# Spreading the last two experts' outputs with one-hot matmuls, and moving the sums in eight chunks

### What is the reference?

```python
# xf: 2048 tokens x 256, normalized
scores = softmax(xf @ gate_w.T)
gate_vals, idx = top_k(scores, 6)
xe = xpad[buf]                                   # (64 experts, 128 places, 256), empty places read a spare row
h  = silu(xe @ w1[e].T) * (xe @ w3[e].T)         # 176 wide
ye = h @ w2[e].T                                 # (64, 128, 256)
routed = sum over the token's 6 choices of gate * ye[expert, place]
z  = silu(xf @ sw1.T) * (xf @ sw3.T) @ sw2.T     # shared expert
out = x + routed + z
```

### What was edited?

Experts 62 and 63 are no longer scattered. While experts 57 to 60 run, VectorE builds, for each of the two experts and each token tile, a 128x128 one-hot matrix from place to token (`slot_hot`). After the last down product TensorE multiplies these by the two experts' scaled rows into the eight PSUM banks, two tiles to a bank, and VectorE adds each bank to `X`. Each sum now takes 31 scatters (experts 0 to 61 in all), sum 0 is loaded first, and loads, adds and stores go in eight chunks of two tiles.

```diff
-            for i, A, adds in ((1, A1, E // 2 - 1), (0, A0, E // 2 + 1)):
+            for i, A, adds in ((0, A0, E // 2 - 1), (1, A1, E // 2 - 1)):
                 sp.wait_ge(added[i], 16 * adds)
-                for g in range(GROUPS):
-                    if i == 1 and g == GROUPS // 2:
-                        sp.wait_ge(last_add, 1)
-                    sp.dma_start(A[:, g * GB:(g + 1) * GB, :], acc_dram[i][...]).then_inc(a_in[i][g], 16)
-            for g in range(GROUPS):
-                sp.wait_ge(sum1, g + 1)
-                sp.dma_start(out[... g * GB:(g + 1) * GB ...], A0[:, g * GB:(g + 1) * GB, :])
+                for c in range(B // CHUNK):                       # CHUNK = 2, B = 16
+                    tiles = slice(c * CHUNK, (c + 1) * CHUNK)
+                    sp.dma_start(A[:, tiles, :], acc_dram[i][...]).then_inc(a_in[i][c], 16)
+            for c in range(B // CHUNK):
+                sp.wait_ge(sum1, c + 1)
+                sp.dma_start(out[... tiles ...], A1[:, tiles, :]).then_inc(s_out, 16)
...
 GpSimd, experts(b):
-                    add_rows(b, j)
+                    if not (last and j >= BLK - ON_CHIP):         # ON_CHIP = 2
+                        add_rows(b, j)
...
 VectorE:
+            def slots_of_tiles(c):
+                if c == 0:
+                    dve.wait_ge(e_down, E - 2 * BLK + SLOT_HOT_PLACES)
+                    for i in range(ON_CHIP):
+                        dve.tensor_tensor(token_in[:, i, :], slot_token[:, E - ON_CHIP + i:E - ON_CHIP + i + 1].to_broadcast([P, B]),
+                                          tile_base[:, :], ALU.subtract).then_inc(token_in_ready, 1)
+                dve.wait_ge(token_in_ready, ON_CHIP)
+                tiles = slice(c * GB, (c + 1) * GB)
+                for i in range(ON_CHIP):
+                    dve.tensor_tensor(slot_hot[:, i, tiles, :], iota_rk[:, :, 0].unsqueeze(1).to_broadcast([P, GB, P]),
+                                      token_in[:, i, tiles].unsqueeze(2).to_broadcast([P, GB, P]), ALU.is_equal
+                                      ).then_inc(slot_hot_ready, 1)
 experts(b):
+                    if 0 <= b * BLK + j - HOT_FROM < GROUPS:      # HOT_FROM = 57, GROUPS = 4
+                        slots_of_tiles(b * BLK + j - HOT_FROM)
...
-            for g, part in enumerate(parts):                      # 4 parts of 4 tiles
-                dve.wait_ge(a_in[1][g], 16)
-                dve.tensor_tensor(A1[:, part, :], A1[:, part, :], X[:, part, :], ALU.add)
-            for g, part in enumerate(parts):
-                dve.wait_ge(a_in[0][g], 16)
-                dve.tensor_tensor(A0[:, part, :], A0[:, part, :], A1[:, part, :], ALU.add).then_inc(sum1, 1)
+            for c, part in enumerate(parts):                      # 8 parts of 2 tiles
+                dve.wait_ge(tail_done, c + 1)
+                dve.tensor_tensor(X[:, part, :], X[:, part, :], bank[TAIL[c]][:, :], ALU.add).then_inc(tail_added, 1)
+            for c, part in enumerate(parts):
+                dve.wait_ge(a_in[0][c], 16)
+                dve.wait_ge(tail_added, c + 1)
+                dve.tensor_tensor(A0[:, part, :], A0[:, part, :], X[:, part, :], ALU.add).then_inc(sum0, 1)
+            for c, part in enumerate(parts):
+                dve.wait_ge(a_in[1][c], 16)
+                dve.wait_ge(sum0, c + 1)
+                dve.tensor_tensor(A1[:, part, :], A1[:, part, :], A0[:, part, :], ALU.add).then_inc(sum1, 1)
...
 TensorE, after the last down product:
+            pe.wait_ge(ye_ready, E)
+            pe.wait_ge(slot_hot_ready, ON_CHIP * GROUPS)
+            pe.wait_ge(z_added, B // 2)
+            for c in range(B // CHUNK):
+                for t in range(CHUNK):
+                    for i in range(ON_CHIP):
+                        last = pe.matmul(bank[TAIL[c]][:, t * L:(t + 1) * L], lhsT=slot_hot[:, i, c * CHUNK + t, :],
+                                         rhs=ye[:, (E - ON_CHIP + i) % YE_R, :], start=i == 0, stop=i == ON_CHIP - 1)
+                last.then_inc(tail_done, 1)
```

More of the change, by code:

```diff
@@ L58 @@
 SPREAD = 56
+CHUNK = 2
+ON_CHIP = 2
+HOT_FROM = 57
 def build(nc, x, ctxT, taps, dskip, gateT, wa, wb, sw13, sw2, out):
@@ L80, in build @@
         token1 = sb("token1", [P, B])
+        tile_base = sb("tile_base", [P, B])
+        token_in = sb("token_in", [P, ON_CHIP, B])
         spare = sb("spare", [P, 1])
@@ L147, in build @@
         SILU = T_flat[:, 2 * FM * FN:].rearrange("p (r c) -> p r c", c=FN)
+        slot_hot = w_sb[:, :, :].rearrange("p r c -> p (r c)")[:, 0:ON_CHIP * B * P].rearrange("p (i t c) -> p i t c", i=ON_CHIP, c=P)
+        SLOT_HOT_PLACES = -(-ON_CHIP * B * P // WA)
         A0 = kT[:, :, :, :].rearrange("p g a c -> p (g a c)").rearrange("p (t d) -> p t d", d=L)
@@ L156, in build @@
         ATT = [(G, U)] * (GROUPS - 1) + [Y[0:2]]
+        TAIL = (0, 1, 5, 6, 7, 2, 3, 4)
         LOGIT = TRB[:, 3 * P:3 * P + E]
@@ L171, in build @@
         xe_in = [sem(f"xe_in{i}") for i in range(XR)]
-        a_in = [[sem(f"routed_in{i}_{g}") for g in range(GROUPS)] for i in range(2)]
+        a_in = [[sem(f"routed_in{i}_{c}") for c in range(B // CHUNK)] for i in range(2)]
         s_out = sem("out_done")
@@ L200, in build @@
         added = [sem(f"added{i}") for i in range(2)]
-        last_add = sem("last_add_issued")
+        token_in_ready, slot_hot_ready, tail_done, tail_added = [sem(n) for n in (
+            "token_in_tile", "slot_hot_ready", "last_expert_spread", "last_expert_added")]
         sum0, sum1 = sem("sum0"), sem("sum1")
@@ L242, in tile_at @@
             return GB * g + d, d % GB
-        def sum_of(e, j):
-            return 0 if isinstance(e, int) and e == E - 1 else j % 2
         def pool_sums(n):
@@ L316, in _ @@
             sp.wait_ge(z_added, B // 2)
-            for i, A, adds in ((1, A1, E // 2 - 1), (0, A0, E // 2 + 1)):
+            for i, A, adds in ((0, A0, E // 2 - 1), (1, A1, E // 2 - 1)):
                 sp.wait_ge(added[i], 16 * adds)
-                for g in range(GROUPS):
-                    if i == 1 and g == GROUPS // 2:
-                        sp.wait_ge(last_add, 1)
-                    sp.dma_start(A[:, g * GB:(g + 1) * GB, :],
-                                 acc_dram[i][g * GB * P:(g + 1) * GB * P, :].rearrange("(t p) d -> p t d", p=P)
-                                 ).then_inc(a_in[i][g], 16)
-            for g in range(GROUPS):
-                sp.wait_ge(sum1, g + 1)
-                sp.dma_start(out.rearrange("b p d -> p b d")[:, g * GB:(g + 1) * GB, :],
-                             A0[:, g * GB:(g + 1) * GB, :]).then_inc(s_out, 16)
-            sp.wait_ge(s_out, 16 * GROUPS)
+                for c in range(B // CHUNK):
+                    tiles = slice(c * CHUNK, (c + 1) * CHUNK)
+                    sp.dma_start(A[:, tiles, :],
+                                 acc_dram[i][c * CHUNK * P:(c + 1) * CHUNK * P, :].rearrange("(t p) d -> p t d", p=P)
+                                 ).then_inc(a_in[i][c], 16)
+            for c in range(B // CHUNK):
+                sp.wait_ge(sum1, c + 1)
+                tiles = slice(c * CHUNK, (c + 1) * CHUNK)
+                sp.dma_start(out.rearrange("b p d -> p b d")[:, tiles, :], A1[:, tiles, :]).then_inc(s_out, 16)
+            sp.wait_ge(s_out, 16 * (B // CHUNK))
             sp.wait_ge(s_blank, 16)
@@ L358, in _ @@
             pool.iota(token1[:, :], pattern=[[P, B]], base=1, channel_multiplier=1,
+                      allow_small_or_imprecise_dtypes=True).then_inc(s_setup, 1)
+            pool.iota(tile_base[:, :], pattern=[[P, B]], base=0, channel_multiplier=0,
                       allow_small_or_imprecise_dtypes=True).then_inc(s_setup, 1)
@@ L470, in add_rows @@
                 pool.wait_ge(ye_ready, e + 1)
-                i = sum_of(e, j)
+                i = j % 2
                 if later(e, 2):
-                    pool.wait_ge(added[i], 16 * ((E // 2) if isinstance(e, int) and e == E - 1 else b * (BLK // 2) + j // 2))
+                    pool.wait_ge(added[i], 16 * (b * (BLK // 2) + j // 2))
                 pool.indirect_dma_start(
@@ L496, in _ @@
                 experts(b)
-            pool.sem_inc(last_add, 1)
         @block.vector
@@ L707, in _ @@
             group(0)
-            dve.wait_ge(s_setup, 8)
+            dve.wait_ge(s_setup, 9)
             for g in range(1, GROUPS):
@@ L790, in _ @@
             dve.wait_ge(z_added, B // 2)
-            parts = [slice(g * GB, (g + 1) * GB) for g in range(GROUPS)]
-            for g, part in enumerate(parts):
-                dve.wait_ge(a_in[1][g], 16)
-                dve.tensor_tensor(A1[:, part, :], A1[:, part, :], X[:, part, :], ALU.add).then_inc(sum0, 1)
-            for g, part in enumerate(parts):
-                dve.wait_ge(a_in[0][g], 16)
-                dve.wait_ge(sum0, g + 1)
-                dve.tensor_tensor(A0[:, part, :], A0[:, part, :], A1[:, part, :], ALU.add).then_inc(sum1, 1)
```

(9 more changed lines are left out.)

### What does the profiler show before the change?

The page is one execution under the profiler, slowest core; times in us unless marked ns, Lnnn a source line. Parts: engine busy times, 40 slices in busy tenths (PEclk is TensorE's granted clock), DMA queues, the critical chain, the costliest instruction groups (busy, mean ns, idle before and its releaser), DMA issues.

```text
span 427.7 us, 6628 instructions
## 1 busy us (share of the span) xinstructions
PE 341.1 (80%) x1786; PEld 261.5 (61%) x1786; DVE 240.4 (56%) x822; ACT 123.9 (29%) x361; POOL 301.3 (70%) x379
## 2 busy tenths in 40 slices
PE   0978686587777499949999999999999999999100
PEld 0867586576676365427776767877666687876000
DVE  5997969979989876813333343433333333343044
ACT  1243012122313359722232333223233222323000
POOL 9699899797586035675778788776887788877410
PEclk9999989989969679959999999999999999999655
DMA  8999950000000000025999999999999995555679
GB/s 274 392 385 368 344 180 22 6 29 15 13 14 21 20 28 28 26 65 132 228 251 259 268 240 260 251 232 250 238 242 249 230 240 130 82 88 72 86 224 339
DMA packets 42323, 72.93 MB, mean 170 GB/s; under 512 B 4912, under 2 KB 31024, under 8 KB 42160
## 3 DMA queue, kind: packets, MB, share of 16 engines
q1 hardware_dynamic: 30000, 55.21, 39.2%
q0 software_dynamic: 12288, 17.31, 22.8%
HBM read 55.19 MB, written 17.31 MB: 169 GB/s over the span
## 4 chain that ended last, share of the span: by engine, by line
PE 47%; DMA 13%; POOL 6%; issue 4%; DVE 3%; ACT 0%; SPq 0%; DVEq 0%; POOLq 0%; ACTq 0%
PE bank L1172 14%; PE bank L1061 9%; DMA routed_sum<-prod,slot_token 8%; PE bank L1191 5%; PE bank L1193 5%; PE bank L1079 5%; DMA qT<-token_rows,slot_token 3%; PE bank L1157 3%; POOL kv L378 2%; DMA kT<-routed_sum 2%; POOL routed_sum L475 1%; PE bank L1181 1%; PE bank L1182 1%; POOL qT L462 1%; DVE prod L528 1%
## 5 line engine op out<-in xcount | busy, mean ns | idle before, releaser
L475 POOL DMA_INDIRECT routed_sum<-prod,slot_token x64 | 101.4, 1585 | 35.9 <-DVE gate L740 10.0
L1172 PE MATMUL bank<-w_sb,xn 128*128 128x352 f32 x256 | 88.4, 469 | 0.3 <-ACT xn L924 0.3
L462 POOL DMA_INDIRECT qT<-token_rows,slot_token x64 | 67.9, 1060 | 20.2 <-issue 14.6
L378 POOL TENSOR_TENSOR kv<-kT 128x256 f32<-128x256 f32 (+1 forms) x128 | 63.4, 525 | 7.8 <-PE bank L985 7.8
L1172 PEld LDWEIGHTS bank<-w_sb,xn 128*128 128x128 f32 x256 | 49.5, 194 | 28.8 <-issue 13.2
L749 DVE TENSOR_TENSOR he<-ge,bank 128x176 f32<-128x176 f32 x64 | 21.6, 337 | 76.3 <-ACT ge L932 76.3
L983 PE MATMUL bank<-kv,T 128*128 128x192 f32 x128 | 38.0, 382 | 28.9 <-DVE prod L528 25.8
L932 ACT ACTIVATE ge<-bank 128x176 f32<-128x176 f32 x64 | 20.3, 317 | 133.3 <-PE bank L1172 133.3
L760 DVE TENSOR_SCALAR prod<-bank,gate 128x256 f32<-128x256 f32 x64 | 30.9, 484 | 49.5 <-PE bank L1193 33.3
L528 DVE TENSOR_TENSOR prod<-bank,qT 128x128 f32<-128x128 f32 (+1 forms) x192 | 51.2, 322 | 6.6 <-POOL o L399 3.5
L1061 PE MATMUL bank<-kT,sw_sb 128*128 128x512 f32 (+1 forms) x96 | 49.6, 622 | 0.0
(11 more groups left out here) (110 smaller groups left out, 558.0 us busy)
## 6 DMA issues: line engine op xcount, KB each, us to landing
w_sb<-in_wa SPq DMA_DIRECT2D x64, 480.0 KB, 5.0
routed_sum<-blank SPq DMA_DIRECT2D x2, 2176.0 KB, 19.4
wb_sb<-in_wb SPq DMA_DIRECT2D x64, 48.0 KB, 5.1
token_rows<-rows SPq DMA_DIRECT2D x16, 136.0 KB, 1.7
T<-in_taps SPq DMA_DIRECT2D x4, 512.0 KB, 7.2
T<-routed_sum SPq DMA_DIRECT2D x4, 512.0 KB, 5.3
kT<-routed_sum SPq DMA_DIRECT2D x4, 512.0 KB, 5.6
out<-kT SPq DMA_DIRECT2D x4, 512.0 KB, 4.2
```

The costliest lines, as they stand in the source:

```text
L378: last = pool.tensor_tensor(kv[:, h % KVR, :, part].rearrange("p a (i j) -> p a i j", i=HH2), ki.unsqueeze(3).to_broadcast([P, LB * GB, HH ...
L462: pool.indirect_dma_start(out=xe[:, s, :], out_offset=None, in_=xf_dram, in_offset=bass.IndirectOffsetOnAxis(ap=slot_token[:, e:e + 1], ax ...
L475: pool.indirect_dma_start(out=acc_dram[i], out_offset=bass.IndirectOffsetOnAxis(ap=slot_token[:, e:e + 1], axis=0), in_=ye[:, j % YE_R, :] ...
L1172: last = pe.matmul(HH[j % 2][:, 0:2 * FI], lhsT=xeT[:, j % 2, k, :], rhs=w_sb[:, r, k * 2 * FI:(k + 1) * 2 * FI], start=k == 0, stop=k == 1)
```

### What were the times without the change?

| | |
|---|---|
| device time, median of 3 | 427.46 us (426.33 to 428.78) |
| profiled execution: own time, span | 429.51 us, 427.7 us |
| PE busy | 341.1 us (80%) |
| DVE busy | 240.4 us (56%) |
| POOL busy | 301.3 us (70%) |
| scatters L475 x64 | 101.4 us, 1585 ns each |
| chain that ended last: DMA of the scatters | 8% of the span |
| chain that ended last: DMA kT<-routed_sum | 2% of the span |
| load of a sum's piece, 512 KB: issue to landing | 5.3 and 5.6 us |
| store of an output piece, 512 KB: issue to landing | 4.2 us |
| store of token_rows, 136 KB: issue to landing | 1.7 us |

### What was predicted before the run?

The scatter chain bound the end; its replacement is serial too: start 398.7, matmuls 13.8 plus 2.5 us at half clock to 415.0, adds 11.7 to 426.7, store 2.7, gaps 0.4, giving 429.8 us, range 425.0 to 434.0.

### Did it help?

| | before | after |
|---|---|---|
| device time, median (4 executions each) | 427.3 us | 432.65 us |
| lowest to highest | 426.33 to 428.78 us | 430.43 to 434.44 us |
| span of the profiled execution | 427.7 us | 432.7 us |
| scatters | 64 | 62 |
| from the start of expert 53's scatter to the end of the span | 49.7 us | 53.2 us |

What follows compares the result with a forecast made beforehand.

Steps and rivals of the forecast that it cites:

- the swap: In the tail, the scatters' gain is spent on matmuls and in-order adds: 429.8 us against 427.7 before.
- the scatters' chain: At the end before: scatters of experts 62 and 63 land at 406.2 and 413.6 us; the change removes both.
- the clock: TensorE in the spread: 4 to 6 us at half clock, 2.5 us lost.
- Matmuls and clock together: On TensorE: 32 matmuls, 13.8 us at full clock, plus 2.5 us lost to half clock, ending near 415.0.
- a time that the change leaves alone: Start of the spread: expert 63's rows scaled at 398.7 us, set by the ring of earlier scatters, unchanged.
- slack: One-hot builds on VectorE fit where scaled rows wait some 5 us for their scatter.
- The 17 operations behind the last matmul: VectorE's in-order queue at the end: 512 columns each, 0.69 us apiece, 11.7 us, ending at 426.7.
- The rest, from the last add to the end: After VectorE's last add: last 256 KB store about 2.7 us, plus 0.4 us for gaps.
- the strongest way to be faster: In the tail: clock stays full and short adds overlap at 0.6 us each, giving 425 us; faster 0.17.

Runs made afterwards that it cites:

- second comparison: The changed kernel itself, unaltered, measured once more against the kernel before, beside the adds in pairs: ratio 1.0055 (1.0016 to 1.0095), median 431.3 us.

### Why was the prediction right, and which of its steps missed?

The prediction was 429.8 us in a range of 425.0 to 434.0, with slower as the likeliest. The kernel took 432.65 us against 427.3, ratio 1.010 (1.0062 to 1.0138), and in a second comparison 1.0055 (1.0016 to 1.0095). It is slower, and what replaced the scatters ate their gain, as was said. But one term of the sum was put at nothing and was not, and others had the wrong size.

**The main cause.** Two chained scatters were swapped for work that is just as serial and a little longer. In the kernel before, 29.0 us pass from the moment when expert 63's rows are scaled (398.67 us) to the end (427.7). In the changed kernel 30.2 us pass (402.54 to 432.7): 16.0 us of matmuls, 10.3 us of adds that VectorE does in order behind the last of them, and 3.7 us until the last store is done. That swap alone costs 1.1 us. The other 2.3 us of what the tail lost come before it: expert 63's rows are scaled 2.3 us later in the tail than before, 1.6 us of it because the one-hot builds slow GpSimd's indirect DMAs. That the queue of adds set the end was shown by pairing the first two loops of adds, with nothing else changed: from the last matmul to the end 10.1 us in place of 14.1, and a ratio to the kernel before of 0.9983 (0.9937 to 1.0029) in place of 1.0055. With that the change is neither a gain nor a loss. Adding the PSUM banks last of all gave 1.0019 (0.9969 to 1.007), because the first piece of the second sum landed only 1 us before the last matmul ended and sixteen adds waited for it.

**In part luck: the size.** The prediction put the whole loss, 2.1 us, into the swap. In the first trace of the changed kernel the swap costs 1.1 us, and the start that was taken as unchanged comes 2.3 us later in the tail; in its second trace it is 0.6 and 1.2 us, 1.8 in all. The sum comes out near the forecast because a swap priced too high and a late start priced at nothing offset each other in part.

**Right: the scatters' chain set the end before, and taking it away frees no more than what replaces it costs.** Before, the last two scatters landed at 406.2 and 413.6 us, and the loads, adds and stores of half the sums stood behind them. In the trace after, no scatter is waited for behind those of experts 60 and 61, all 4 MB are loaded by about 418 us, and DMA then moves nothing from 420 to 424 us, waiting for VectorE.

**Right in kind: the clock.** The prediction said that TensorE's clock would be at half for the first 4 to 6 us of the spread and that this would cost 2.5 us. In the profiled execution it was at half until 406.5 us, 3.9 us into the spread, and came back after about six busy microseconds, as had been read from the trace before. The spread took 16.0 us, against 14.1 us at full clock in three of the variants: 1.9 us. Matmuls and clock together had been put at 16.3. The clock did not fall in every execution: without the builds, and with the PSUM banks added last, the trace shows it at 1.00 all through the spread. Ten added matmuls in TensorE's waits, whose result nobody reads, kept the clock full, but they also delayed the last down products, and no gain can be seen in the time (ratio 1.0059, 1.0013 to 1.0105); the interval leaves room for one of 2 us.

**Wrong: "a time that the change leaves alone".** The sum let the spread begin at 398.7 us as before, and held that the builds of the one-hot matrices fall in slack. VectorE had that slack, the scaled rows did wait some 5 us for their scatter. But the builds were judged by the engine that runs them, and not by the engine beside it. Where one of GpSimd's indirect DMAs started while a build was under way, a gather took 1.62 us in place of 1.06 and a scatter 1.80 to 1.91 in place of 1.59, and GpSimd sets the pace there, with 0.3 us between one indirect DMA and the next. This made the scatters of experts 60 and 61 come 1.6 us later, and 0.9 to 1.8 us later over the traces of five executions with builds. In the changed kernel without the builds, where the spread multiplied by whatever lay in that memory, the indirect DMAs were back at 1.06 and 1.59 us, and the kernel took 0.9979 (0.9935 to 1.0023) of the time before. A further 0.7 us was the down product of expert 63 at half clock, which the prediction counted in the spread alone; the second trace of the same kernel, with that product at full clock, does not have it. The other 1.5 us by which the profiled spread began later were there before any of the builds. The Trainium skill, page "SBUF — State Buffer", section "Who interferes with whom", says that a VectorE instruction with two inputs in SBUF contends with a GpSimd instruction that reads SBUF; the builds compare two SBUF operands and the indirect DMAs take their indices from SBUF, and the 0.55 us per gather agree with that, though no run here varied the operands. The same section reports that `tensor_tensor` was not seen to stall a DMA; the builds are `tensor_tensor` instructions, and here GpSimd's instruction for an indirect DMA did take longer beside them, so the measurement decides.

**Mis-sized, and cancelling in part: the end.** The 17 operations behind the last matmul were put at 0.69 us each, 11.7 us. They took 10.3: one takes 0.69 us, but independent ones start every 0.60 us. The rest, from the last add to the end, was put at 3.1 us and took 3.7, though the store itself was rightly sized (2.7 us estimated, 2.8 us the median of eight). Together 14.1 us against 14.8. The forecast for the strongest way to be faster, a full clock and adds at 0.60 us, was written as 425 us; its own terms give 425.8. The adds did run at that pace, and the full clock came in some executions, but the later start was missing there too.

**What did not set the end.** Moving the sums in eight pieces, alone in the kernel before, gave 0.9989 (0.9949 to 1.0028), though in its trace the part behind the last scatter took 15.5 us in place of 14.1. In the changed kernel the pieces were loaded before the adds needed them.

What stays open is how often the clock falls ahead of the spread over many executions, and so what it costs in the median, and why a build slows an indirect DMA. How much of the whole time the builds cost is known only from the tails of single traces.

### What carries over to other kernels?

Before a serial wait is replaced by work on other engines, write down the whole new chain to the last store; here 14 to 16 us of matmuls and 10 us of adds behind them ate all that two scatters had cost. On an in-order engine, put each operation at the earliest place where its input is there: one loop in place of two took 4 us off the tail. Work put into one engine's idle time must also be checked against the engine next to it, most of all when that one sets the pace.

### What did the runs show of the hardware?

- GpSimd's indirect DMAs took longer when they started while VectorE ran a build (a compare of 128x512 with both inputs in SBUF, 0.8 us each, two in a row): up to 1.62 us in place of 1.06 for a gather, up to 1.91 us in place of 1.59 for a scatter. A gather that began 0.1 us ahead of a build (at 381.42 us in the changed kernel) kept its 1.06 us.
- VectorE's adds of 128x512 show 0.69 us each, but start every 0.60 us when they are independent, and every 0.79 us where the second waits for the first (412.15 and 412.94 us in the kernel that adds the bank last, 418.08 and 418.87 us in the one with the adds in pairs).
- A 256 KB load issued behind eight others landed after 7.1 us (405.04 to 412.12 us in the kernel that adds the bank last), so the first piece of the second sum came when the spread was nearly done.
- The fall of TensorE's clock differs between traces with almost the same work ahead of it: in the changed kernel it was at half from about 400 us, behind a gap of 1.45 us in TensorE's work; in two variants, with the banks added last and without the builds, it stayed full all through the spread behind gaps of 1.36 and 1.25 us. In the second trace of the changed kernel it was still full behind a gap of 1.44 us and fell only at about 402.6 us.
